# An audio tower's mixture of experts: the third expert layer with its weights stationary and its output turned back a step later

**Trace summary.** One profiled execution on the slowest core, in us unless ns is written; L12 is line 12 of the kernel. 1 busy time (PEld: TensorE's weight loads), 2 busy tenths in 40 slices (PEclk: granted clock), 3 DMA queues, 4 the chain that ended last, 5 costly groups with the idle time before them and its releaser, 6 DMA issues.

```text
span 406.1 us, 9479 instructions
## 1 busy us (share of the span) xinstructions
PE 355.6 (88%) x2678; PEld 285.0 (70%) x2678; DVE 296.2 (73%) x1158; ACT 279.5 (69%) x583; POOL 160.4 (39%) x165
## 2 busy tenths in 40 slices
PE   0436787999999999999999999999999999999994
PEld 0324575767878787868687878787877787777564
DVE  5445466678787888889797978887888886757540
ACT  1355446597787878787878787879696967646540
POOL 0040425161717172635354453536271718062100
PEclk9999555699999999999999999999999999999998
DMA  5112101000110102020202020202020000000000
GB/s 124 45 34 43 24 16 38 2 1 2 30 30 24 36 19 42 6 51 2 54 0 57 0 57 0 57 0 57 0 52 5 19 0 21 2 19 2 19 21 21
DMA packets 29437, 10.44 MB, mean 26 GB/s; under 512 B 24814, under 2 KB 29286, under 8 KB 29414
## 3 DMA queue, kind: packets, MB, share of 16 engines
q1 hardware_dynamic: 28866, 9.86, 10.4%
q10 hardware_dynamic: 548, 0.30, 0.3%
HBM read 7.09 MB, written 3.07 MB: 25 GB/s over the span
## 4 chain that ended last, share of the span: by engine, by line
PE 77%; DVE 7%; ACT 6%; issue 4%; DMA 2%; POOL 1%; SPq 0%; POOLq 0%; ACTq 0%; DVEq 0%
PE bt L486 16%; PE bh L401 11%; PE bt L537 6%; PE bs L578 5%; PE bs L632 5%; PE bh L379 4%; PE bh L380 4%; PE bx L653 4%; PE bl L371 4%; PE bx L424 3%; PE bk L417 3%; ACT e L685 2%; DVE kk L1105 2%; DMA x_in<-x_dram 2%; PE bk L455 2%
## 5 line engine op out<-in xcount | busy, mean ns | idle before, releaser
L685 ACT ACTIVATE e<-bh,cols 128x375 f32<-128x375 f32 x192 | 101.0, 571 | 5.3 <-PE bh L380 2.2
L401 PE MATMUL bh<-e,w 128*128 128x375 f32 x192 | 74.7, 485 | 0.1
L486 PE MATMUL bt<-w,e2g 128*125 128x64 f32 x576 | 72.6, 277 | 0.0
L486 PEld LDWEIGHTS bt<-w,e2g 128*125 128x125 f32 x576 | 69.1, 189 | 0.6
L917 DVE TENSOR_TENSOR e2g<-e,bk 128x375 f32<-128x375 f32 x96 | 51.8, 542 | 6.6 <-PE bk L417 4.7
L326 POOL TENSOR_TENSOR bn<-bn,minus_half 128x1 f32<-128x1 f32 x16 | 8.9, 558 | 85.7 <-DVE bn L1126 85.7
L905 DVE SCALAR_TENSOR_TENSOR y<-xT,cols,y 128x375 f32<-128x375 f32 x64 | 38.9, 607 | 4.6 <-ACT y L774 2.9
L379 PE MATMUL bh<-l,stack_hi 128*128 128x375 f16 x96 | 31.7, 331 | 8.7 <-ACT e L685 8.6
L336 POOL TENSOR_TENSOR kn<-kn,minus_half 64x2 f32<-64x2 f32 x16 | 11.1, 697 | 69.2 <-DVE kn L1228 69.2
L401 PEld LDWEIGHTS bh<-e,w 128*128 128x128 f32 x192 | 32.5, 190 | 6.3 <-issue 0.7
L424 PE MATMUL bx<-const_in,x_in 125*128 125x125 f32 x96 | 18.8, 312 | 17.9 <-DMA x_in<-x_dram 10.4
(11 more groups left out here) (159 smaller groups left out, 886.2 us busy)
## 6 DMA issues: line engine op xcount, KB each, us to landing
x_in<-x_dram SPq DMA_DIRECT2D x32, 187.5 KB
out_dram<-y_out SPq DMA_DIRECT2D x32, 93.8 KB
stack<-stack_dram SPq DMA_DIRECT2D x1, 336.0 KB
const_in<-squares_const SPq DMA_DIRECT2D x1, 192.0 KB, 2.4
w<-w_dram ACTq DMA_DIRECT2D x1, 192.0 KB
w<-w_dram SPq DMA_DIRECT2D x1, 96.0 KB
head<-head_dram ACTq DMA_DIRECT2D x1, 48.2 KB
pick_in<-pick_const ACTq DMA_DIRECT2D x1, 36.0 KB
```

The costliest lines, as they stand in the source:

```text
L401: nc.tensor.matmul(bh[i % 2][:, 0:T], w2[:, j, :], e1[:, j, b * NT:(b + 1) * NT, :], start=True, stop=True).then_inc(E2P.sem, 1)
L486: i = nc.tensor.matmul(dst, e2g[:, j, g, :], w3[:, j, :], start=False, stop=j == J - 1)
L685: nc.scalar.activation(dst[:, j, b * NT:(b + 1) * NT, :], bh[i % 2][:, 0:T].rearrange("p (j t) -> p j t", j=NT), ACT.Relu, bias=bias[:, j: ...
```

**Old kernel.**

| | us |
|---|---|
| median of 3 runs | 407.31 (407.22 to 407.48) |
| the profiled execution, its own time | 407.97 |
| span of the profile | 406.1 |
| PE busy | 355.6 (88%) |
| DVE busy | 296.2 (73%) |
| ACT busy | 279.5 (69%) |
| POOL busy | 160.4 (39%) |
| third layer, f32 matmuls at L486 | 72.6 busy, 576 instructions |

**Reference program.**

```python
h = tok(x)            # depthwise conv (5 taps, stride 2), batch norm over time and channel, PReLU
h = h + attn(layernorm(h))                 # linear attention with 64 channels
h = h + ffn(layernorm(h))                  # 6 experts, the best two of each token

def ffn(features):
    rh = relu(features @ router_w1 + router_b1)
    top_w, top_i = top_k(softmax(rh @ router_w2 + router_b2), 2)
    weights = softmax(top_w)
    h1 = relu(einsum('bsd,edh->bseh', features, expert_w1) + expert_b1)
    h2 = relu(einsum('bseh,ehf->bsef', h1, expert_w2) + expert_b2)
    out = einsum('bsef,efo->bseo', h2, expert_w3) + expert_b3
    return sum(take_along_axis(out, top_i) * weights)
```

**Modification.** The stationary operand of the third layer becomes w3 (64 columns) and 375 gated tokens stream in one matmul. The two batches are put on output partitions 0 to 63 and 64 to 127 of `bt`. The result has channels on partitions. ScalarE copies it to `e_out`, and TensorE transposes `e_out` back in three pieces as its first work of the next step. VectorE then adds it to `y_out`; before, GpSimd added it in the same step. The whole layer stands at the end of a step; before, its first half stood ahead of the matmuls of L653. On GpSimd the copy of the residual to `y_out` moves from the middle to the end of a step. The pipeline has one more stage, O.

```diff
-        e_out = sb("e_out", [TP, G, C])
+        e_out = sb("e_out", [128, NT, TP])
...
-        EO = Chain(sem("experts_out"), "product0 product1 copy")
+        EO = Chain(sem("experts_out"), "product copy turn")
...
-                if N:
-                    if A:
-                        pool.wait_ge(KN.sem, KN.at("rlen", a))
-                    pool.wait_ge(YR.sem, YR.at(1, n))
-                    pool.wait_ge(EO.sem, EO.at("copy", n))
-                    nc.gpsimd.tensor_tensor(y_out[:, slot, :, :], y_out[:, slot, :, :],
-                                            e_out[:, :, :], ALU.add).then_inc(YS.sem, 1)
...
-            def third_layers(n, slot, B_, half):
-                pe.wait_ge(GA.sem, GA.at(2 * J - 1 + half, n))
...
-                for g in range(half * NT, (half + 1) * NT):
-                    dst = bt[0:TP, g * C:(g + 1) * C]
-                    nc.tensor.matmul(dst, gateT[:, slot, g, :], b3_parts[:, :],
+            def third_layers(n, slot, B_):
+                pe.wait_ge(GA.sem, GA.at(2 * J, n))
...
+                for b in range(2):
+                    nc.tensor.matmul(bt[b * C:(b + 1) * C, 0:T], b3_parts[:, :],
+                                     gateT[:, slot, b * NT:(b + 1) * NT, :],
                                      start=True, stop=False)
-                    for j in range(J):
-                        i = nc.tensor.matmul(dst, e2g[:, j, g, :], w3[:, j, :],
+                for j in range(J):
+                    for b in range(2):
+                        i = nc.tensor.matmul(bt[b * C:(b + 1) * C, 0:T], w3[:, j, :],
+                                             e2g[:, j, b * NT:(b + 1) * NT, :],
                                              start=False, stop=j == J - 1)
                 i.then_inc(EO.sem, 1)
+            def turn_out(o):
+                pe.wait_ge(EO.sem, EO.at("copy", o))
+                for j in range(NT):
+                    i = nc.tensor.transpose(bt[0:TP, j * 128:(j + 1) * 128], e_out[:, j, :], ident)
+                i.then_inc(EO.sem, 1)
             def step(s, slot, at_work):
+                if O:
+                    turn_out(o)
...
-                if N:
-                    third_layers(n, slot, B_, 0)
                 if F:
                     pe.wait_ge(BN.sem, BN.at("prelu", f))
...
                     expert1(m, 5, N)
                 if N:
-                    third_layers(n, slot, B_, 1)
+                    third_layers(n, slot, B_)
...
-                    nc.scalar.activation(e_out[:, :, :], bt[0:TP, 0:G * C].rearrange(
-                        "p (g c) -> p g c", g=G), ACT.Copy).then_inc(EO.sem, 1)
+                    nc.scalar.activation(e_out[:, :, :], bt[:, 0:T].rearrange(
+                        "p (j t) -> p j t", j=NT), ACT.Copy).then_inc(EO.sem, 1)
...
+                if O:
+                    dve.wait_ge(YR.sem, YR.at(1, o))
+                    dve.wait_ge(EO.sem, EO.at("turn", o))
+                    V.tensor_tensor(
+                        y_out[:, 1 - slot, :, :].rearrange("p (b j) c -> p b j c", b=2),
+                        bt[0:TP, 0:NT * 128].rearrange("p (j b c) -> p b j c", j=NT, b=2),
+                        y_out[:, 1 - slot, :, :].rearrange("p (b j) c -> p b j c", b=2),
+                        ALU.add).then_inc(YS.sem, 1)
```

More of the change, by code:

```diff
@@ L230, in peeled @@
             def peeled(s):
-                run(s, s % 2, [s == 0] + [0 <= s - stage < PAIRS for stage in range(5)])
+                run(s, s % 2, [s == 0] + [0 <= s - stage < PAIRS for stage in range(6)])
             first = 6
@@ L237, in steps @@
                 for parity in range(2):
-                    run(2 * half + parity, parity, [False] + [True] * 5)
-            for s in range(PAIRS, PAIRS + 4):
+                    run(2 * half + parity, parity, [False] + [True] * 6)
+            for s in range(PAIRS, PAIRS + 5):
                 peeled(s)
@@ L296, in step @@
             def step(s, slot, at_work):
-                S, F, A, B_, M, N = at_work
-                f, a, b, m, n = s, s - 1, s - 2, s - 3, s - 4
+                S, F, A, B_, M, N, O = at_work
+                f, a, b, m, n, o = s, s - 1, s - 2, s - 3, s - 4, s - 5
                 if M:
@@ L313, in step @@
                                             ALU.add).then_inc(AT.sem, 1)
[L314 to L323, removed]
                 if F:
@@ L351, in step @@
                                             ALU.pow).then_inc(L1.sem, 1)
-                if N:
-                    if A:
-                        pool.wait_ge(KN.sem, KN.at("rlen", a))
-                    pool.wait_ge(YR.sem, YR.at(1, n))
-                    pool.wait_ge(EO.sem, EO.at("copy", n))
-                    nc.gpsimd.tensor_tensor(y_out[:, slot, :, :], y_out[:, slot, :, :],
-                                            e_out[:, :, :], ALU.add).then_inc(YS.sem, 1)
+                if M:
+                    pool.wait_ge(AT.sem, AT.at("h2", m))
+                    if worked(m - 2):
+                        pool.wait_ge(stored[1 - slot], 16 * (m - 2 - (1 - slot)) + 32)
+                    pool.sem_inc(carrier)
+                    nc.gpsimd.tensor_copy(y_out[:, 1 - slot, :, :], h2[:, 1 - slot, :, :]
+                                          ).then_inc(YR.sem, 1)
             steps(pool, step)
@@ L470, in queries @@
                 split_product(bx[:, 0:T], l1, Q0, 128, h_).then_inc(QC.sem, 1)
-            def third_layers(n, slot, B_, half):
-                pe.wait_ge(GA.sem, GA.at(2 * J - 1 + half, n))
[L475 to L480, removed]
-                for g in range(half * NT, (half + 1) * NT):
-                    dst = bt[0:TP, g * C:(g + 1) * C]
-                    nc.tensor.matmul(dst, gateT[:, slot, g, :], b3_parts[:, :],
+            def third_layers(n, slot, B_):
+                pe.wait_ge(GA.sem, GA.at(2 * J, n))
+                if B_:
+                    pe.wait_ge(AT.sem, AT.at("scaled", n + 2))
+                elif worked(n - 1):
+                    pe.wait_ge(YS.sem, YS.at(1, n - 1))
+                for b in range(2):
+                    nc.tensor.matmul(bt[b * C:(b + 1) * C, 0:T], b3_parts[:, :],
+                                     gateT[:, slot, b * NT:(b + 1) * NT, :],
                                      start=True, stop=False)
-                    for j in range(J):
-                        i = nc.tensor.matmul(dst, e2g[:, j, g, :], w3[:, j, :],
+                for j in range(J):
+                    for b in range(2):
+                        i = nc.tensor.matmul(bt[b * C:(b + 1) * C, 0:T], w3[:, j, :],
+                                             e2g[:, j, b * NT:(b + 1) * NT, :],
                                              start=False, stop=j == J - 1)
                 i.then_inc(EO.sem, 1)
+            def turn_out(o):
[3 more added lines that the diff above has]
+                i.then_inc(EO.sem, 1)
             def step(s, slot, at_work):
-                S, F, A, B_, M, N = at_work
-                f, a, b, m, n = s, s - 1, s - 2, s - 3, s - 4
+                S, F, A, B_, M, N, O = at_work
+                f, a, b, m, n, o = s, s - 1, s - 2, s - 3, s - 4, s - 5
+                if O:
+                    turn_out(o)
                 if F:
@@ L532, in step @@
                     if worked(n - 1):
-                        pe.wait_ge(EO.sem, EO.at("copy", n - 1))
+                        pe.wait_ge(YS.sem, YS.at(1, n - 1))
                     elif worked(b - 1):
@@ L862, in step @@
                     if worked(n - 1):
-                        act.wait_ge(YS.sem, YS.at(1, n - 1))
-                    act.wait_ge(EO.sem, EO.at("product1", n))
-                    nc.scalar.activation(e_out[:, :, :], bt[0:TP, 0:G * C].rearrange(
-                        "p (g c) -> p g c", g=G), ACT.Copy).then_inc(EO.sem, 1)
+                        act.wait_ge(EO.sem, EO.at("turn", n - 1))
+                    act.wait_ge(EO.sem, EO.at("product", n))
+                    nc.scalar.activation(e_out[:, :, :], bt[:, 0:T].rearrange(
+                        "p (j t) -> p j t", j=NT), ACT.Copy).then_inc(EO.sem, 1)
             steps(act, step)
@@ L913, in gated @@
                     if worked(n - 1):
-                        dve.wait_ge(EO.sem, EO.at("product1", n - 1))
+                        dve.wait_ge(EO.sem, EO.at("product", n - 1))
                 dve.wait_ge(E2A.sem, E2A.at(i + 1, n))
@@ L1037, in step @@
                     if worked(n - 2):
-                        dve.wait_ge(EO.sem, EO.at("product1", n - 2))
+                        dve.wait_ge(EO.sem, EO.at("product", n - 2))
                     dve.wait_ge(RT.sem, RT.at("turn", n))
```

**Estimate beforehand.** TensorE was taken to bound the steady steps. Twelve steps with a wait for h add 5 us, the last four give back 1.0 us each, leaving +1 us; 2 us for handovers makes 410 us, range 400 to 437.

**After the run.** The edit cost 2.3% of the run time.

| | before | after |
|---|---|---|
| median, us | 407.39 (407.22 to 407.75, 4 runs) | 416.29 (415.10 to 419.53, 4 runs) |
| the profiled execution, its own time, us | 407.97 | 419.53 |
| span of the profile, us | 406.1 | 417.7 |

The ratio of the times is 1.023, with a 95% interval from 1.0167 to 1.0292: the kernel became slower, by about 9 us. The forecast was 410 us, with a range from 400 to 437.

What follows compares the result with a forecast made beforehand.

Steps and rivals of the forecast that it cites:

- The two column halves overlap: Third layer on TensorE: passes of one column half overlap passes of the other, chance 0.7; no row showed it yet.
- 2.2 us for the layer: Third layer's TensorE time per step if the halves overlap, against 4.28 us before and 4.1 us one after another.
- The turn waits 0.75 us for ScalarE's copy: Start of the next step on TensorE: 0.75 us wait plus 0.33 us of transposes, so work starts 1.08 us later.
- The layer's first half was filler ahead of the centring matmuls: Ahead of L653: without that half TensorE arrives at 206.43 and waits 1.4 us for h.
- h comes 1.08 us later with the router product: VectorE follows TensorE's router product, so h is ready at 207.80 instead of 206.72.
- The steady step grows by 0.4 us: Step end at 211.34 against 210.97 with halves overlapping, +2.3 us unpaired; twelve of sixteen steps, +5 us.
- the turn at 0.43 us instead of 0.33: Three transposes at the head of the next step on TensorE, forecast to add 0.33 us.
- The last four steps give back 1.0 us each: Last four of sixteen steps, without the wait for h: 4.28 - 2.2 - 1.08 = 1.0 us each comes back.
- the 2 us set aside for handovers: Whole kernel: 2 us added for handovers on top of the +1 us from the steps.
- halves that would not overlap: Third layer unpaired: step +2.3 us instead of +0.4, kernel at 435 to 438 us.

**Why the prediction was right in its mechanism, and where its sum was off.**

The main cause of the 9 us is this. The swap of operands did what it was to do: the third layer takes 2.07 us of TensorE per step instead of 4.28. But as the change places the work, TensorE no longer sets the step; a loop of waits through three engines does. It starts at h, the PReLU's output, which VectorE writes. VectorE goes on from h to the router's weights; ScalarE waits for these with an exponential and then runs an unbroken row (the squares and the copy of the centred h, two ReLUs, the biased copy of h, the copy of the output); the turn at the head of the next step waits for that copy; TensorE's work up to the router's products stands behind the turn, and VectorE follows these products to the next h. TensorE's own path from h to the same copy, through the matmuls that centre h and the layer, is just as long: in one steady step of the trace its last pass ends at 215.53 us and the copy starts at 215.58. The loop takes 21.80 us against 21.13 us of the step before, 0.67 us more in each of eleven steady steps, 7.4 us.

Between the last product ahead of the centring matmuls and the first work of the next step the terms in that step are: the layer -2.21 us, a wait of 1.50 us for h, a wait of 0.75 us for the copy, 0.43 us of turn, and 0.15 us at the handovers around the layer and in the centring matmuls, together +0.62 us.

That it is the loop, and not the operations, is shown by moving them. With the same operations, the layer split around the centring matmuls, the turn behind two expert products and VectorE's add of the turned output between the two scalings that open its step, the step is 20.85 us and the kernel takes 399.83 us, ratio to before 0.978 (0.9705 to 0.9855). That the longest wait, the one for h, was not the cost by itself is shown by two single moves: with only the layer split, TensorE's wait for h vanished, the wait ahead of the turn grew by about as much, the step stayed at 21.80 us and the time was 422.67 us; with 1.4 us of unneeded products in the place of the wait the step stayed at 21.80 us again, at 415.51 us. The trace says why: the centring matmuls end 0.59 us before ScalarE, still waiting for VectorE, can use them. The shorter wait for the copy did cost: with only the turn later the step fell to 21.43 us and the time to 409.88 us.

Point by point:

- *The two column halves overlap, taken at a chance of 0.7.* Right. Twelve passes take 1.89 us, 0.158 us each, where full-width passes follow one another at 0.32 us. The Trainium skill, "TensorEngine Tiling (Array Packing)", Key Properties, says that tiles can execute in parallel; this trace agrees, for two halves and f32. The Trainium skill, in the same section, also says that a change of the tiling mode drains TensorE; 0.10 us more than the usual distance lies between the last full-width product and the first of the layer (213.03 to 213.29, where 0.16 is usual), and whether that is the drain no run shows. The forecast's 2.2 us for the layer was slightly more than half of its own 4.1 us; 2.07 us was measured.
- *The turn waits 0.75 us for ScalarE's copy, and everything behind it comes later.* Right: 0.75 us. The reason had more to it. The prediction let ScalarE wait for the layer, as it did before; with the shorter layer ScalarE's own row ends no earlier than the layer, and a still shorter stretch of TensorE there gains nothing: with the layer split the step stayed at 21.80 us.
- *The layer's first half was filler ahead of the centring matmuls, and h comes 1.08 us later with the router product.* Right: a wait of 1.4 us was forecast, and 1.33 and 1.45 us in turn were measured. What the forecast did not see is that ScalarE's row, which does not go through this wait, reaches the copy just as late, so that filling the wait wins nothing. That h follows TensorE is shown by the turn moved later: the step got shorter and this wait did not grow.
- *The steady step grows by 0.4 us.* The mechanism was right, the size low: 0.67 us. What lacked were 0.15 us of handovers inside the step, and the turn at 0.43 us instead of 0.33; a wait for h 0.13 us longer than forecast and a layer 0.13 us shorter cancel.
- *The last four steps give back 1.0 us each.* The forecast let 1.0 us come back in each of the four steps in which no new h is made. This is the step of the sum that failed most. From the last h to the end the kernel took 73.2 us before (406.1 - 332.90) and 72.6 us after (417.7 - 345.13): 0.6 us came back, not 4. TensorE did have less work in that stretch, 58.6 us busy instead of 64.8, but it waited 3.5 us for the copy ahead of five turns, 2.8 us instead of 0.7 for ScalarE's ReLUs, and 1.3 us once more for h. The forecast had counted the wait for the copy there; the longer wait for the ReLUs, ahead of products that the layer's first half used to stand among, it had at nothing. With the three moves the same stretch took 68.0 us (398.3 - 330.28).
- *Not in the prediction at all: the granted clock.* In three steady steps of the profiled execution it fell to the lower level behind the wait for h, 1.56 us each, 4.7 us of the 11.6 us by which that execution is longer. With the layer split alone the wait was 1.82 to 1.95 us in one piece, and there were six falls; with products in the place of the wait there were none. How much of the median's 9 us the falls are stays open: with the wait filled the ratio was 1.0175 (1.0132 to 1.0217) against 1.023 (1.0167 to 1.0292), and the intervals overlap.

The measured sum of the profiled execution is then 11 x 0.67 + 3 x 1.56 - 0.6 = 11.5 us, against 11.6 us between the spans. That the time lay in the range was luck in part: the 2 us set aside for handovers, and an upper side made wide for halves that would not overlap, had room for terms that were missing.

**What to carry to other kernels.**

A change that makes the busiest engine's work shorter also takes away what hid its waits: before counting the gain, follow each result that the engine will now reach earlier, and each new hand-over to another engine and back, once around the pipeline. In a loop of waits through several engines the longest wait need not be the costly one: filling the wait for h left the step as it was, while taking the shorter wait for the copy out of the way made it 0.37 us shorter. A fair test is whether the step gets shorter, not whether the wait is gone. To find the loop, look in each engine's row for the instruction that waited, and not for the next one that reads the result: here the squares stood behind an exponential that waited for another engine. When a result is handed to another engine and taken back, put other work of the first engine between, and put the in-order receiver's instruction ahead of any that waits for something late (0.55 us a step here with the layer split, nothing without).

**What the runs showed of the hardware that had not been expected.**

- f32 matmuls of 64 output columns on the two column halves ran in pairs over a whole row: twelve passes of 375 columns in 1.89 us, although each product is two passes into the same half.
- The granted clock of TensorE fell to its lower level (1.2 GHz) behind waits of 1.45 to 1.69 us and of 1.82 to 1.95 us, in some steps and not in others: in three of the twelve steps with waits of 1.2 to 1.7 us for h, in six of the eleven steady steps with waits of 1.8 to 2.0 us for the copy, in none where the wait was filled. A fall cost about 1.6 us.
